# A relational graph layer with residual norm: products summed on GpSimd, x split on VectorE, biases seeded by ScalarE

### What is the reference?

```python
def rgcn_layer(x, src, dst, edge_type, W, root, bias):
    out = x @ root + bias
    for r in range(16):                        # mean over edges of relation r, 64 blocks of 4x4
        mask = edge_type == r
        s = segment_sum(x[src] * mask[:, None], dst, N)
        h = s / maximum(segment_sum(mask, dst, N), 1)[:, None]
        out += einsum('nbi,bio->nbo', h.reshape(N, 64, 4), W[r]).reshape(N, 256)
    return out

# x: 100000 x 256 f32; 25000 edges, sorted by dst
h = relu(rgcn_layer(x, src, dst, edge_type, W1, root1, bias1))
y = layernorm(x + rgcn_layer(h, src, dst, edge_type, W2, root2, bias2))
```

### Which lines change?

- The low part of x (low_x) moves from GpSimd to VectorE, which reads the transposed x in PSUM; the plain copy of it to SBUF, by ScalarE, and its tile xt go away.
- The sum over four products moves from one reduction on VectorE to two additions on GpSimd, add_halves (in place) and add_pairs.
- The bias of layer 2 comes into PSUM by a ScalarE copy (seed_z) and no longer by a matmul (but for the first half of group 0); that of layer 1, already a ScalarE write, becomes a plain copy.
- carry_rows, the aggregate matmul, its copy and its store work on the chunk of the step before.
- The orders of the steps on all engines change; normalise is cut in two halves that run in the next step.

```diff
...
-            def low_x(g, k, m=P):
-
-                b = g.at % 2
-                pool.wait_ge(xt_copied, g.times(2, 1 + k))
-                nc.gpsimd.tensor_tensor(xt_lo[:, b, k, 0:4 * m], xt[:, k, 0:4 * m],
-                                        xt_hi[:, b, k, 0:4 * m].bitcast(F32), ALU.subtract).then_inc(xt_split, 1)
...
+            def add_halves(n):
+
+                four = prod[:, n.at % 2, :].rearrange("p (k i) -> p k i", i=4)
+                pool.wait_ge(ea.prod, n.at + 1)
+                nc.gpsimd.tensor_tensor(four[:, :, 0:2], four[:, :, 0:2], four[:, :, 2:4],
+                                        ALU.add).then_inc(ea.half, 1)
+
+            def add_pairs(n):
+
+                b = n.at % 2
+                four = prod[:, b, :].rearrange("p (o b i) -> p o b i", o=4, i=4)
+                pool.wait_ge(ea.half, n.at + 1)
+                if n.at >= 2:
+                    pool.wait_ge(ea.agg, n.at - 1)
+                nc.gpsimd.tensor_tensor(msg[:, b, :].rearrange("p (b o) -> p o b", o=4), four[:, :, :, 0],
+                                        four[:, :, :, 1], ALU.add).then_inc(ea.red, 1)
...
             for k in range(NG + 1):
-                g3 = Idx(k + 3)
                 ns = (k,) if k < SINGLE else (2 * k - SINGLE, 2 * k - SINGLE + 1)
                 if k >= SINGLE + PAIRED:
                     ns = ()
-                if not past(g3):
-                    low_x(g3, 0, size(g3))
-                    low_x(g3, 1, size(g3))
                 for n in ns:
+                    add_halves(Idx(n))
                     if n + A_LEAD < NCH:
                         src_gather(Idx(n + A_LEAD))
+                    add_pairs(Idx(n))
...
-            def xt_copy(g, k, m=P):
+            def high_x(g, k, m=P):
 
                 b = g.at % 2
                 if g.at >= 2:
                     act.wait_ge(h_done, g.times(2, -2))
-                if g.at >= 1:
-                    act.wait_ge(xt_split, g.times(2, k - 1))
                 act.wait_ge(xt_done, g.times(2, 1 + k))
-                nc.scalar.copy(xt[:, k, 0:4 * m], psum[:, XT[k], 0:4 * m])
                 nc.scalar.copy(xt_hi[:, b, k, 0:4 * m], psum[:, XT[k], 0:4 * m]).then_inc(xt_copied, 1)
 
+            def seed_z(g, q, m=P):
+
+                act.wait_ge(z_added, g.times(2, q))
+                nc.scalar.copy(psum[0:m, ZB, :].rearrange("p (a d) -> p a d", a=2),
+                               b2_seed[0:m, :].unsqueeze(1).broadcast_to([m, 2, D])).then_inc(z_seeded, 1)
+
             def seed(g, j, m=P):
 
                 act.wait_ge(h_split, g.times(2, j - 1))
-                nc.scalar.activation(psum[:, HT[j], 0:4 * m], ones_r[:, 0:4 * m].bitcast(F32), ACT.Copy,
-                                     scale=b1_cols[:, j:j + 1]).then_inc(seeded, 1)
+                nc.scalar.copy(psum[:, HT[j], 0:4 * m],
+                               b1_cols[:, j:j + 1].broadcast_to([P, 4 * m])).then_inc(seeded, 1)
...
-            def normalise(g, m=P):
+            def normalise(g, q, m=P):
                 act.wait_ge(nb_done, g.times(1, 1))
-                for t in range(4):
+                for t in (2 * q, 2 * q + 1):
                     last = nc.scalar.activation(zg[0:m, g.at % 2, t, :], zg[0:m, g.at % 2, t, :],
                                                 ACT.Identity, bias=nb_d[0:m, t:t + 1], scale=rs_d[0:m, t:t + 1])
-                last.then_inc(y_done, 1)
+                if q:
+                    last.then_inc(y_done, 1)
...
-            def step(g, ns):
-                g1, g2, g3 = g.plus(1), g.plus(2), g.plus(3)
+            def step(g, ns, late):
+                before, g1, g2, g3 = g.plus(-1), g.plus(1), g.plus(2), g.plus(3)
+                if g.at > 0:
+                    normalise(before, 0, size(before))
+                seed_z(g, 1, size(g))
                 if not past(g1):
                     relu(g1, 0, size(g1))
-                if ns:
-                    carry_rows(ns[0])
+                if g.at > 0:
+                    normalise(before, 1, size(before))
                 if not past(g1):
                     relu(g1, 1, size(g1))
+                for n in late[0:1]:
+                    carry_rows(n)
+                if not past(g1):
+                    seed_z(g1, 0, size(g1))
                 if not past(g2):
                     seed(g2, 0, size(g2))
-                if ns:
-                    aggregate_copy(ns[0])
-                if not past(g2):
                     seed(g2, 1, size(g2))
+                for n in late[0:1]:
+                    aggregate_copy(n)
+                if not past(g3):
+                    high_x(g3, 0, size(g3))
+                    high_x(g3, 1, size(g3))
                 deviation(g, size(g))
-                if not past(g3):
-                    xt_copy(g3, 0, size(g3))
-                    xt_copy(g3, 1, size(g3))
-                if len(ns) > 1:
-                    carry_rows(ns[1])
-                normalise(g, size(g))
-                if len(ns) > 1:
-                    aggregate_copy(ns[1])
+                for n in late[1:2]:
+                    carry_rows(n)
+                    aggregate_copy(n)
...
+            def low_x(g, k, m=P):
+
+                b = g.at % 2
+                dve.wait_ge(xt_copied, g.times(2, 1 + k))
+                if g.at >= 2:
+                    dve.wait_ge(h_done, g.times(2, -2))
+                nc.vector.tensor_tensor(xt_lo[:, b, k, 0:4 * m], psum[:, XT[k], 0:4 * m],
+                                        xt_hi[:, b, k, 0:4 * m].bitcast(F32), ALU.subtract).then_inc(xt_split, 1)
...
-            def step(g, ns):
-                g1 = g.plus(1)
+            def step(g, ns, late):
+                g1, g2 = g.plus(1), g.plus(2)
                 more = not past(g1)
                 add_x(g, 0, size(g))
-                if ns:
-                    chunk_messages(ns[0])
-                    sum_messages(ea, ns[0])
-                add_x(g, 1, size(g))
+                for n in ns[0:1]:
+                    chunk_messages(n)
+                if len(ns) > 1:
+                    suffix_matrix(ea, ns[0])
+                if not past(g2):
+                    low_x(g2, 0, size(g2))
+                    low_x(g2, 1, size(g2))
                 if more:
                     low_h(g1, 0, size(g1))
+                    low_h(g1, 1, size(g1))
+                add_x(g, 1, size(g))
                 statistics(g, 0, size(g))
-                if more:
-                    low_h(g1, 1, size(g1))
-                if len(ns) > 1:
-                    suffix_matrix(ea, ns[1])
-                    chunk_messages(ns[1])
-                    sum_messages(ea, ns[1])
+                for n in ns[1:2]:
+                    chunk_messages(n)
                 statistics(g, 1, size(g))
                 before_moments(g)
                 moments(g, size(g))
                 if g.i is None and g.at + 1 < TYPE_PIECES:
                     mark_types(g.at + 1)
-                if ns and not past_chunks(ns[-1].plus(1)):
-                    suffix_matrix(ea, ns[-1].plus(1))
+                for n in ns[-1:]:
+                    suffix_matrix(ea, n)
                 scales(g, size(g))
...
-                    pe.wait_ge(xt_copied, g.times(2, k - 1))
+                    pe.wait_ge(xt_split, g.times(2, k - 1))
...
                 pe.wait_ge(h_split, g.times(2, 2))
-                if g.at > 0 or q > 0:
-                    pe.wait_ge(z_added, g.times(2, q))
-                nc.tensor.matmul(psum[0:m, ZB, :], ones_r[:, 0:m], b2_rows[:, :, :].rearrange("p a d -> p (a d)"),
-                                 start=True, stop=False)
+                seeds = q > 0 or g.i is not None or g.at > 0
+                if seeds:
+                    pe.wait_ge(z_seeded, g.times(2, q))
+                else:
+                    nc.tensor.matmul(psum[0:m, ZB, :], ones_r[:, 0:m], b2_rows[:, :, :].rearrange("p a d -> p (a d)"),
+                                     start=True, stop=False)
                 for a in range(2):
                     t = 2 * q + a
                     for j in range(2):
                         for part, root in ((ht_lo, root2_hi), (ht_hi, root2_lo), (ht_hi, root2_hi)):
                             last = nc.tensor.matmul(
                                 psum[0:m, ZB, a * D:(a + 1) * D], part[:, j, t * m:(t + 1) * m], root[:, j, :],
-                                start=False, stop=(a == 1 and j == 1 and part is ht_hi and root is root2_hi))
+                                start=False, stop=(a == 1 and j == 1 and part is ht_hi and root is root2_hi),
+                                skip_group_check=seeds)
...
-            def step(g, ns):
+            def step(g, ns, late):
                 g1, g3 = g.plus(1), g.plus(3)
                 if not past(g1):
                     layer1(g1, 0, size(g1))
+                    layer1(g1, 1, size(g1))
                 layer2(g, 1, size(g))
-                if not past(g1):
```

(70 more changed lines are left out.)

### What does the profiler show before the change?

One profiled execution on the slowest core, in us unless ns is written; L12 is line 12 of the kernel. 1 busy time (PEld: TensorE's weight loads), 2 busy tenths in 40 slices (PEclk: granted clock), 3 DMA queues, 4 the chain that ended last, 5 costly groups with the idle time before them and its releaser, 6 DMA issues.

```text
span 2553.1 us, 53977 instructions
## 1 busy us (share of the span) xinstructions
PE 2411.3 (94%) x14252; PEld 2025.2 (79%) x14252; DVE 2318.2 (91%) x5410; ACT 1806.3 (71%) x3962; POOL 1742.9 (68%) x1606
## 2 busy tenths in 40 slices
PE   1699999999999999999999999789999999999997
PEld 1488888888888788888888887568888888888886
DVE  6799999999998899999999998669999999999998
ACT  0488989998988899889998987545444444444444
POOL 3476777777777677776777776547777777777775
PEclk9899999999999999999999999899999999999999
DMA  6397666555666755666555655345555555554442
GB/s 115 96 254 220 188 183 190 184 181 187 185 184 178 170 182 181 189 184 189 184 181 184 187 185 166 119 127 153 152 150 151 148 148 147 147 147 142 136 126 60
DMA packets 229635, 419.88 MB, mean 164 GB/s; under 512 B 48628, under 2 KB 153204, under 8 KB 229308
## 3 DMA queue, kind: packets, MB, share of 16 engines
q1 hardware_dynamic: 177516, 323.17, 37.2%
q0 software_dynamic: 51200, 94.10, 18.1%
q10 hardware_dynamic: 864, 2.01, 0.6%
HBM read 248.41 MB, written 181.85 MB: 169 GB/s over the span
## 4 chain that ended last, share of the span: by engine, by line
DVE 28%; issue 27%; ACT 20%; PE 20%; DMA 2%; DVEq 1%; ACTq 1%; SPq 0%; POOLq 0%; POOL 0%
DVE st_d L818 10%; PE psum L1261 7%; ACT zg L669 7%; ACT xt_hi L653 6%; PE psum L1294 4%; DVE work L979 3%; ACT ht_hi L641 3%; ACT xt L652 3%; DVE mv_d L829 2%; DVE work L985 2%; PE psum L1285 2%; PE psum L1149 2%; DVE work L966 1%; DVE zg L807 1%; DVE ht_lo L797 1%
## 5 line engine op out<-in xcount | busy, mean ns | idle before, releaser
L520 POOL TENSOR_TENSOR xt_lo<-xt,xt_hi 128x512 fp32r<-128x512 f32 x392 | 510.8, 1323 | 336.5 <-ACT xt_hi L653 336.5
L979 DVE SCALAR_TENSOR_TENSOR work<-work,psum 128x1024 f32<-128x1024 f32 x400 | 486.1, 1215 | 11.7 <-issue 10.8
L985 DVE TENSOR_REDUCE work<-work 128x256 f32<-128x1024 f32 x400 | 486.3, 1216 | 7.0
L1138 PE MATMUL psum<-root_hi,ht_lo 128*128 128x256 f32 x1568 | 437.1, 279 | 0.0
L1138 PE MATMUL psum<-root_lo,ht_hi 128*128 128x256 f32 x1568 | 437.0, 279 | 0.0
L1138 PE MATMUL psum<-root_hi,ht_hi 128*128 128x256 f32 x1568 | 436.8, 279 | 0.0
L669 ACT ACTIVATE zg<-zg,nb_d,rs_d 128x256 f32<-128x256 f32 (+1 forms) x784 | 410.1, 613 | 1.3 <-DVE nb_d L837 1.3
L1261 PE MATMUL psum<-root_sb,work 128*128 128x256 f32 x1600 | 380.5, 381 | 4.3 <-ACT work L749 4.3
L807 DVE TENSOR_TENSOR zg<-psum,xg 128x512 f32<-128x512 f32 x392 | 269.9, 689 | 93.8 <-PE psum L1138 74.2
L641 ACT ACTIVATE ht_hi<-psum 128x512 fp32r<-128x512 f32 x392 | 233.9, 597 | 136.1 <-PE psum L1122 88.4
L1261 PEld LDWEIGHTS psum<-root_sb,work 128*128 128x128 f32 x1600 | 289.7, 191 | 35.9 <-ACT work L749 4.6
(11 more groups left out here) (122 smaller groups left out, 5256.2 us busy)
## 6 DMA issues: line engine op xcount, KB each, us to landing
xg<-in_x SPq DMA_DIRECT2D x195, 512.0 KB, 5.6
out_y<-zg SPq DMA_DIRECT2D x195, 512.0 KB
src_rows<-work SPq DMA_DIRECT2D x200, 128.0 KB, 4.2
agg<-work SPq DMA_DIRECT2D x200, 128.0 KB
work<-src_rows SPq DMA_DIRECT2D x200, 128.0 KB, 2.1
work<-agg SPq DMA_DIRECT2D x200, 128.0 KB, 2.1
trow<-typ_slots SPq DMA_DIRECT2D x16, 600.0 KB, 5.4
work<-in_x,src_sb POOLq DMA_INDIRECT x200, 5.4
```

The source lines that it names most:

```text
L520: nc.gpsimd.tensor_tensor(xt_lo[:, b, k, 0:4 * m], xt[:, k, 0:4 * m], xt_hi[:, b, k, 0:4 * m].bitcast(F32), ALU.subtract).then_inc(xt_spli ...
L979: nc.vector.scalar_tensor_tensor(out_ap, four, scalar, w_ap, op, ALU.mult).then_inc(e.prod, 1)
L985: nc.vector.tensor_reduce(msg[:, b, :].rearrange("p (b o) -> p o b", o=4), prod[:, b, :].rearrange("p (o b i) -> p o b i", o=4, i=4), AX.X ...
L1138: last = nc.tensor.matmul(psum[0:m, ZB, a * D:(a + 1) * D], part[:, j, t * m:(t + 1) * m], root[:, j, :], start=False, stop=(a == 1 and j ...
```

### How fast was the old version?

| | before |
|---|---|
| time, median of 3 runs | 2551.86 us |
| profiled execution | 2555.01 us, span 2553.1 us |
| TensorE busy | 2411.3 us (94%) |
| VectorE busy | 2318.2 us (91%) |
| ScalarE busy | 1806.3 us (71%) |
| GpSimd busy | 1742.9 us (68%) |
| mean granted clock of TensorE | 0.986 |
| in the dense stage: aggregate copy, deviation, bias matmul (ns of one) | 376, 298, 443 |
| in the dense stage: reduction of products, product, subtraction on GpSimd (ns of one) | 1222, 1209, 1295 |
| in the dense stage: from one layer1 matmul (512 columns, 12 a group) to the next | 0.23 us |
| in the dense stage: reciprocal and nb_d, which make up scales (ns of one) | 178, 162 |

### What was predicted before the run?

The prediction took a long loop of dependent operations through one group to bound the dense stage: links sum to 10.2 us a step in place of 7.9, 195 x 2.3 = 450 us more, so 2995 us, between 2880 and 3090.

### What happened to the run time?

The edit cost 20.8% of the run time.

The changed kernel takes 3080.36 us (3076.43 to 3083.47, four runs) against 2550.15 us for the kernel before in the same comparison: 1.2078 times, interval 1.2057 to 1.2099. That is 530 us slower. It lies inside the predicted range, near its upper end; the point forecast was 2995 us.

A forecast was written before the change was run, and what follows sets the result against it.

The forecast's parts named there:

- a long loop: Dense stage: one group's dependent operations follow one another, 10.2 us a step in place of 7.9; slower at 0.91.
- half a normalise: ScalarE, between first and second relu: counted as a link of the loop at 1.05 us.
- the second branch of the loop: ScalarE behind seed_z: two seeds 1.1, aggregate copy 0.3, two high_x 1.0, deviation 0.3, then VectorE's scales 0.35 us.
- the sum: Loop links counted from add_x(g, 0) to add_x(g+1, 0), ScalarE overlaps of about 0.09 us included: 10.2 us.
- the term that was too small: Dense stage: a step of about 10.2 us in place of 7.9, 195 x 2.3 = 450 us.
- What was put at nothing: TensorE: layer2 counted at 1.5 us, 12 matmuls 0.113 us apart, with no term for a slower clock.
- a loop through TensorE at 9.9 us: TensorE's own loop: 2.8 for layer1, 1.5, 2.2, 1.4, 0.6 and 1.4 give 9.9 us.
- What the change was to bring: Two bias matmuls off TensorE, about 0.45 us a step; if TensorE stays the limit, about 2465 us; faster 0.07.

The follow-up runs named there:

- five orders of the kernel before: Changed kernel with three TensorE, VectorE and ScalarE orders of before, plus deviation ahead of high_x copies and carry_rows between relus: 2542.24 us, 0.9932 times the kernel before.
- two of the new orders: Kernel before, no operation moved; TensorE takes both layer1 halves ahead of layer2(g,1), VectorE both low_h ahead of add_x(g,1): 2824.22 us against 2556.51.
- three orders put back: Changed kernel with layer2(g,1) between layer1 halves, add_x(g,1) ahead of low_h, seed_z and both normalise halves ahead of first relu: 2713.45 us, 1.0613 times before.

### Why was the prediction right, and what it sized too small?

The prediction was that the time goes from 2552 to 2995 us, because the new orders on the engines close a long loop; the kernel took 3080 us. The main cause is that: the orders of the steps on TensorE, VectorE and ScalarE, not the operations that the change moved. With all moved operations and five orders of the kernel before, the kernel took 2542.24 us, 0.9932 times the kernel before; with two of the new orders and no moved operation it took 268 us more than the kernel before.

- **Which loop.** It was forecast that relu of the next group waits for the second half of layer2, which now stands behind both layer1 halves, and that half a normalise, the second relu, low_h, add_x and the new PSUM seed follow one after another. The trace after shows these in this order, with overlaps of about 0.1 us. ScalarE waits 119.9 us in 600 for layer2, where all its waits before a relu were 36.3 us in the kernel before. With only the two orders of TensorE and VectorE put into the kernel before, it took 2824.22 us in place of 2556.51.
- **That an operation in the loop costs its time, however idle its engine is.** 1.05 us were counted for half a normalise between the two relus. Moved ahead of the first relu, where ScalarE waits anyway, it gave 215 us, 1.1 us a step. Some of this is TensorE's clock, which rose from 0.956 to 0.987. Against the kernel with 18 unread matmuls a step more, which has the clock at 0.986, a regular step is 0.84 us shorter (9.57 and 10.41 us); that is nearer to the worth of the place alone.
- **That the second branch of the loop counts.** The forecast took the two seeds, the copies and the deviation ahead of VectorE's next add_x into the sum. With three orders put back, deviation and carry_rows still stood where the change has them, and the kernel took 2713.45 us; with these two put back as well, 2542.24, so 171 us, 0.9 us a step, for the two together. That VectorE's wait of 1.2 us a step for the deviation went away with it speaks for the deviation; no run separates the two. My own expectation for the kernel with three orders put back (2460 to 2560 us) had forgotten this branch.
- **That the largest wait of TensorE is not the cause.** The aggregate matmul waits 110.9 us in 600 for carry_rows. With it behind the transposes the kernel took 3079.11 us: the wait went over to the next matmul group.
- **The length of a step, and the term that was too small.** The forecast was 10.2 us in place of 7.9, 2.3 more. Regular steps, those outside the first 15, the last 15 and 30 in the middle where add_x waits for stores, take 10.69 us in place of 7.80, 2.88 more before rounding. Of the missing 0.6 us a step, 0.27 go away when the gap of TensorE is filled with unread matmuls (10.41 us); 0.2 is what the loop is then still longer than the sum, which was thus good to 2%; 0.1 is the step of the kernel before, taken as 7.9 us in place of 7.80.
- **What was put at nothing: TensorE's clock.** TensorE had a granted clock of 1.00 between 130 and 1400 us before. After, it idles about 2 us a step ahead of the aggregate, and stretches of a step run at 0.50 granted, which is 1.2 of 2.4 GHz: there one 128x256 matmul of layer2 starts 0.21 us after another in place of 0.114. The forecast had counted a loop through TensorE at 9.9 us, inside the longer one of 10.2. It gets longer than that one when the clock halves: from 250 to 900 and from 1300 to 2000 us, the time from one aggregate matmul to the next is 10.45 us as the mean of the 92 steps in which the first half of layer2 took 1.4 us, and 11.42 us in the 16 in which it took 2.7 (18 lay between). Over the run the granted clock fell from 0.986 to 0.956. The added matmuls brought it to 0.986 and the time to 3045.27 us, 35 us less. A regular step gained 0.27 us, which would be 53 us; some of it was lost again where add_x waits for stores, and why it waits longer there, no run shows.
- **Luck at the upper end.** 2.88 us in each of the 195 steps would be 562 us, and the dense stage grew by only 527. The last steps make the difference: seven of them work off two chunks each, and they took 14.05 us before and 11.98 after. Had they grown like the others, the kernel would have taken about 3115 us (an estimate from these steps), above the range that ended at 3090.
- **What the change was to bring.** TensorE lost the bias matmuls, about 0.45 us a step or 90 us, and VectorE's busy time stayed (2318.2 and 2320.6 us). With the five orders put back only 15.6 us showed, and they came from the seven steps with two chunks (10.31 us in place of 14.05, 26 us in all): a regular step takes 7.86 us there and 7.80 in the kernel before. TensorE is then busy for 388 of 400 us and VectorE for 372; TensorE waits 0.28 us a step for the new seed of layer 2. Whether this wait eats up the gain, no run shows.

The Trainium skill (Trainium Architecture — The Big Picture, Inside one NeuronCore) says that each engine has its own instruction stream and that they meet only through semaphores. The trace agrees: an operation that is ready does not pass one that waits ahead of it in the same stream, as the aggregate's gap of 2.1 us shows. In the kernel that has the transposes of x ahead of the aggregate, they start at once (at 1005.72 us), while the aggregate has to wait for its rows until 1008.02. The Trainium skill (TensorE: Matmul & The Clock Gate, What's actually happening) describes the half clock as the default that activity releases; the 0.50 and 1.00 in the trace agree, and so does the granted clock of 0.986 with the gap filled.

### What carries over to other kernels?

Before engines' orders are changed, follow one group once around: sum the durations of what must happen one after another until the same operation of the next group can start, on every branch, and compare the sum with the busiest engine. An operation in that loop costs nearly its full time (0.84 us a step for one of 1.08 us here) even on an engine that is a third idle, so put work that nobody waits for (a normalise, copies for later groups) behind the links of the loop, and a short link that another engine waits for (a deviation, a seed) ahead of them. A large wait on the busiest engine only says where it stands; move the waiting instruction, and if the wait moves to another one and the time stays, look for the loop. Where new orders leave TensorE idle in every step, reckon the loop through it at half pace too: here a loop that was summed to 9.9 us took 11.4 us with one half of layer2 at half pace.

### What was new about the hardware?

- In this kernel TensorE idled 2 us once in a step of some 10.7 us and ran parts of many steps at 0.50 granted clock: in 55 of 193 steps the first half of layer2 was slowed in part or in whole, and the mean granted clock of 400 us stretches was 0.93 to 0.96. Adding 18 matmuls a step, 2.1 us of work whose result nobody reads, left 2 such steps of 193 and made the kernel 35 us faster.
- A ScalarE activation with a per-partition scale, from a tile of ones into PSUM, took 692 ns for 128x512; a plain copy from a column broadcast along the row took 581 ns for the same write. Scale and input changed together, so which of them saves the time is open.
- GpSimd's in-place addition of strided pairs (128x512 outputs) took 1037 ns, its subtraction of contiguous rows with an fp32r output of the same size 1295 to 1323 ns in the kernel before. Layout and output type both differ, and spans on GpSimd are rough.
